# TensorE's attention products of the two duos placed on either side of the first turning, and some turnings given a bank of their own

## What was changed

Five things: (1) on TensorE the first duo's products stay ahead of the first turning, and the second duo's go behind it. (2) In a step that has no side job, or whose first is a "mean" or "sums", the second turning becomes a side job itself ("turn") and goes through the rotating banks instead of `psT`; the signal of copied turnings is one for each duo parity. (3) The division by row sums moves from GpSimd to VectorE in steps 7 to 9 and 32 to 36 of an image as well (not for the last image). (4) Where ScalarE copies the second turned duo, it does so ahead of the second duo's exponents; in step 22 of an image VectorE copies it. (5) VectorE copies the second turned duo behind the step's very first side job alone, not behind its own first side job, whichever that was; where that job is the key and query projection of pair 2, the copy goes between the job's two halves.

```diff
--- before.py
+++ after.py
@@ -151,6 +151,8 @@
 def plan():
 
     jobs = {g: [] for g in range(-SS, SS * B + ATTEND + 3)}
+
+    alone = {g: [("turn",) + divmod(2 * (g - TURN) + 1, STEPS)] for g in range(TURN, SS * B + TURN)}
     cluster = [cluster_jobs(img) for img in range(B)]
     attention = [attention_jobs(img) for img in range(B)]
     for g in jobs:
@@ -162,6 +164,8 @@
         for n in range(max(len(own), len(middle))):
             mixed += middle[n:n + 1] + own[n:n + 1]
         jobs[g] = lead + mixed + end
+        if not jobs[g] or jobs[g][0][0] in ("mean", "sums"):
+            jobs[g] = alone.get(g, []) + jobs[g]
     return jobs
 
 
@@ -169,7 +173,7 @@
 END = max(JOBS) + 1
 BY = {"qk": ("act", "dve", "dve"), "v": "act", "proj": "dve", "shift": "dve", "mean": "dve", "centres": "dve",
       "spread": "dve", "pixels": "dve", "feat": "act", "tok": "dve", "sums": "dve", "simT": "dve", "sumsT": "dve",
-      "agg": "dve", "gout": "dve", "out0": "dve"}
+      "agg": "dve", "gout": "dve", "out0": "dve", "turn": "turned"}
 
 
 def emptier(job):
@@ -195,7 +199,11 @@
 
 
 
-    return "dve" if g < SS * (B - 1) and CHUNKS <= g % SS < MINIMA[1] else "pool"
+
+    k = g % SS
+    if g >= SS * (B - 1):
+        return "pool"
+    return "dve" if MEAN0 <= k <= CENTRE + 1 or CHUNKS <= k < MINIMA[1] or k >= MEAN1 else "pool"
 
 
 
@@ -204,7 +212,7 @@
 
 def copier(g):
 
-    return "act" if g < SS * (B - 1) and CHUNKS <= g % SS < MEAN1 else "dve"
+    return "act" if g < SS * (B - 1) and CHUNKS <= g % SS < MEAN1 and g % SS != COSINES[1] - 1 else "dve"
 
 
 def for_scalar(g):
@@ -358,9 +366,12 @@
         s_rden = Signal("row_sums_inverted", SS)
         s_norm = Signal("probabilities_divided", SS)
         s_tr = Signal("probabilities_turned", STEPS)
-        s_trs = Signal("turned_probabilities_copied", STEPS)
+        s_trs = [Signal(f"turned_probabilities_copied_{n}", SS) for n in range(2)]
         s_av = Signal("attention_ready", 2 * NBAND)
         s_on = Signal("attention_copied", 3 * NBAND)
+
+        def turned_bank(img, d):
+            return psX[INDEX["turn", img, d] % 3] if ("turn", img, d) in INDEX else psT
 
         def probabilities(k):
 
@@ -643,7 +654,7 @@
             def copy_turned(img, d):
                 m = 256 * len(DUOS[d])
                 act.wait_ge(s_tr.sem, s_tr.at(img, d + 1))
-                nc.scalar.activation(probT[:, d % 2, 0:m], psT[0:KA, 0:m], ACT.Copy).then_inc(s_trs.sem, 1)
+                nc.scalar.activation(probT[:, d % 2, 0:m], turned_bank(img, d)[0:KA, 0:m], ACT.Copy).then_inc(s_trs[d % 2].sem, 1)
 
             def copy_attention(img, d):
 
@@ -748,11 +759,11 @@
 
                 for job in mine[0:1]:
                     empty(job)
-                for img, d in now[1:2]:
-                    exponent(img, d, 0)
                 if copier(g) == "act":
                     for img, d in turned[1:2]:
                         copy_turned(img, d)
+                for img, d in now[1:2]:
+                    exponent(img, d, 0)
                 for job in mine[1:2]:
                     empty(job)
                 for img, d in now[1:2]:
@@ -820,7 +831,7 @@
             def copy_turned(img, d):
                 m = 256 * len(DUOS[d])
                 dve.wait_ge(s_tr.sem, s_tr.at(img, d + 1))
-                nc.vector.tensor_copy(probT[:, d % 2, 0:m], psT[0:KA, 0:m]).then_inc(s_trs.sem, 1)
+                nc.vector.tensor_copy(probT[:, d % 2, 0:m], turned_bank(img, d)[0:KA, 0:m]).then_inc(s_trs[d % 2].sem, 1)
 
             def shift(img, g):
                 dve.wait_ge(s_rstd.sem, s_rstd.at(img, g + 1))
@@ -875,7 +886,7 @@
                     dve.wait_ge(s_chain.sem, s_chain.at(img, done + 7))
                     nc.vector.tensor_tensor(sims, won, wide(norms), ALU.mult).then_inc(s_won.sem, 1)
 
-            def empty(job):
+            def empty(job, amid=lambda: None):
                 dve.wait_ge(s_job.sem, INDEX[job] + 1)
                 kind, img = job[0:2]
                 ps = psX[INDEX[job] % 3]
@@ -892,6 +903,8 @@
                     else:
 
                         for e in range(2):
+                            if e == 1:
+                                amid()
                             dst = rows(kpad[64 * e:64 * e + 64, 1, :], WP)[:, PAD + QB * b:PAD + QB * b + QB, PAD:PAD + W]
                             last = nc.vector.tensor_scalar(dst, rows(ps[64:128, 0:BAND]), KBIAS(1)[64:128], None, ALU.add)
                         last.then_inc(done, 1)
@@ -1074,14 +1087,26 @@
                         dve.wait_ge(s_job.sem, INDEX[job] + 1)
                         chunk(job[2] + 2)
                 own = [job for job in JOBS[g] if emptier(job) == "dve" and job not in urgent]
-                for job in own[0:1]:
+                second = duos(g - TURN)[1:2] if copier(g) == "dve" else ()
+
+                def copy_second():
+                    for img, d in second:
+                        copy_turned(img, d)
+
+
+                early = [job for job in own if job == JOBS[g][0]]
+                if early and early[0][0] == "qk" and early[0][3] == 2:
+                    empty(early[0], copy_second)
+                else:
+                    for job in early:
+                        empty(job)
+                    copy_second()
+                late = [job for job in own if job not in early]
+                for job in late[0:1]:
                     empty(job)
-                if copier(g) == "dve":
-                    for img, d in duos(g - TURN)[1:2]:
-                        copy_turned(img, d)
                 if lay:
                     amid_jobs(*lay)
-                for job in own[1:]:
+                for job in late[1:]:
                     empty(job)
                 if lay:
                     after_jobs(*lay)
@@ -1103,7 +1128,13 @@
                 for _ in range(n):
                     mm_t(psS[0][:, 0:128], id_s[:, :], id_s[:, :])
 
+            def copied(img, d):
+                pe.wait_ge(s_trs[d % 2].sem, s_trs[d % 2].at(img, d // 2 + 1))
+
             def emptied(job):
+                if job[0] == "turn":
+                    copied(job[1], job[2])
+                    return
                 pe.wait_ge(s_emp[emptier(job)].sem, EMPTIED[job])
                 if job[0] == "qk" and job[3] == 2:
                     pe.wait_ge(s_two.sem, s_two.at(job[1], job[2] + 1))
@@ -1113,6 +1144,10 @@
                 if INDEX[job] >= 3:
                     emptied(ORDERED[INDEX[job] - 3])
                 ps = psX[INDEX[job] % 3]
+                if kind == "turn":
+
+                    turn(img, job[2])
+                    return
                 if kind == "qk":
                     b, k = job[2:]
                     pe.wait_ge(s_xband.sem, s_xband.at(img, b + 1))
@@ -1236,10 +1271,10 @@
                               start=True, stop=True)
                 last.then_inc(s_job.sem, 1)
 
-            def attend(img, step):
-                for d in (2 * step, 2 * step + 1):
+            def attend(img, *duos_now):
+                for d in duos_now:
                     units = DUOS[d]
-                    pe.wait_ge(s_trs.sem, s_trs.at(img, d + 1))
+                    copied(img, d)
                     four = units[0][2] < 2
                     b = units[0][0]
                     if d == FIRST[b]:
@@ -1284,15 +1319,20 @@
                 last.then_inc(s_scores.sem, 1)
 
             def turn(img, d):
-
                 pe.wait_ge(s_norm.sem, s_norm.at(img, d // 2 + 1))
-                if d or img:
-                    pe.wait_ge(s_trs.sem, s_trs.at(img, d))
+                alone = ("turn", img, d) in INDEX
+                if not alone and (d or img):
+
+                    before = divmod(STEPS * img + d - 1, STEPS)
+                    copied(*(before if ("turn",) + before not in INDEX else divmod(STEPS * img + d - 2, STEPS)))
+                ps = turned_bank(img, d)
                 for j in range(len(DUOS[d])):
                     for k in range(2):
-                        last = mm_t(psT[0:KA, 256 * j + 128 * k:256 * j + 128 * k + 128],
-                                    prob[:, (STEPS * img + d) % PROBS, j, KA * k:KA * k + KA], id_s[:, :])
-                last.then_inc(s_tr.sem, 1)
+                        one = mm_t(ps[0:KA, 256 * j + 128 * k:256 * j + 128 * k + 128],
+                                   prob[:, (STEPS * img + d) % PROBS, j, KA * k:KA * k + KA], id_s[:, :])
+                        if k == 0 and alone and j == len(DUOS[d]) - 1:
+                            one.then_inc(s_job.sem, 1)
+                one.then_inc(s_tr.sem, 1)
 
             pe.wait_ge(s_first.sem, 16 * len(FIRSTS))
             pe.wait_ge(s_init.sem, INITS)
@@ -1301,16 +1341,20 @@
                 if duos(g):
                     scores(*divmod(g, SS))
                 turned = duos(g - TURN)
-                if duos(g - ATTEND):
-                    attend(*divmod(g - ATTEND, SS))
+                attended = duos(g - ATTEND)
```

(11 more changed lines are left out.)

## The computation

```python
x = x + _L0_conv_ref(_gn(x), ...)      # clustering: 1x1 convs, cosines, sigmoid, argmax, mean, 1x1 conv
x = x + _L1_conv_ref(_gn(x), ...)      # neighbourhood attention
...
qkv = jnp.einsum('bcyx,oc->boyx', x, qkv_w) + qkv_b[None, :, None, None]
...                                     # 6 heads of 32 channels, keys and values padded by 3
attn = jnp.stack([jnp.einsum('bhdyx,bhdyx->bhyx', q, kp[..., window i]) for i in range(49)], axis=2)
attn = jax.nn.softmax(attn + bias, axis=2)
out = out + attn[:, :, i][:, :, None] * vp[..., window i]          # summed over i
out = jnp.einsum('bcyx,oc->boyx', out, proj_w) + proj_b[None, :, None, None]
```

## Where the time went without the edit

| what | value |
|---|---|
| time, median of 3 runs | 1000.28 us (999.34 to 1002.74) |
| the profiled execution, its time | 1000.66 us |
| its span on the slowest core | 998.9 us (cores 992.5 to 998.9) |
| TensorE matmuls, busy | 911.0 us (91%) |
| VectorE, ScalarE, GpSimd busy | 64%, 61%, 37% |
| chain that ended last | PE 74%, DVE 10%, ACT 7%, issue 5%, POOL 2% |
| granted TensorE clock of the cores, mean | 0.973 to 0.990 |

### Its profile

How to read it: one execution, slowest core, us unless ns; L and a number is a source line. 1 busy time by engine, 2 the same in 40 slices (tenths; PEclk the granted TensorE clock), 3 DMA queues, 4 the chain that set the end, 5 groups by cost and what they waited for, 6 DMA issues and landing times.

```text
span 998.9 us, 28586 instructions; the slowest of 8 cores (992.5 to 998.9 us)
## 1 busy us (share of the span) xinstructions
PE 911.0 (91%) x10800; PEld 613.7 (61%) x10800; DVE 635.4 (64%) x2202; ACT 606.0 (61%) x1990; POOL 366.7 (37%) x268
## 2 busy tenths in 40 slices
PE   2889888999999999999989899999999899999987
PEld 1666556666665756666665655676666666666654
DVE  5566468566766586755866677755776656666563
ACT  3272476656657477556668658565676556566673
POOL 4140025366522224267522222465632222233341
PEclk9999989999999899999999999999999899999998
DMA  7131302130140311221222132201112030311220
GB/s 178 33 80 32 70 15 60 27 82 8 47 104 17 85 50 54 53 46 36 53 59 56 44 83 67 54 15 40 33 36 65 15 91 25 76 55 48 60 47 29
DMA packets 58863, 53.16 MB, mean 53 GB/s; under 512 B 10196, under 2 KB 55960, under 8 KB 58728
## 3 DMA queue, kind: packets, MB, share of 16 engines
q1 hardware_dynamic: 57380, 50.64, 21.0%
q10 hardware_dynamic: 1348, 0.71, 0.3%
HBM read 31.11 MB, written 20.28 MB: 51 GB/s over the span
## 4 chain that ended last, share of the span: by engine, by line
PE 74%; DVE 10%; ACT 7%; issue 5%; POOL 2%; DMA 1%; ACTq 0%; DVEq 0%; POOLq 0%
PE bank L1293 14%; PE bank L1120 11%; PE bank L1177 10%; PE bank L1282 9%; PE bank L1134 8%; PE bank L1259 7%; PE bank L1128 7%; PE bank L1235 3%; ACT probT L646 3%; ACT sq L672 2%; DVE probT L823 2%; ACT prob L637 2%; DVE kpad L896 1%; DVE msc L815 1%; PE bank L1204 1%
## 5 line engine op out<-in xcount | busy, mean ns | idle before, releaser
L601 POOL TENSOR_TENSOR prob<-prob,rden 128x784 f32<-128x784 f32 x109 | 163.7, 1502 | 386.8 <-DVE rden L1061 386.8
L637 ACT ACTIVATE prob<-msc,nmx 128x196 f32<-128x196 f32 x588 | 263.5, 450 | 22.4 <-DVE nmx L815 11.4
L646 ACT ACTIVATE probT<-bank 112x512 f32<-112x512 f32 x211 | 125.1, 593 | 209.6 <-PE bank L1293 209.5
L815 DVE CUSTOM_DVE_ANT_0 msc<-bank,bmask 128x196 f32<-128x196 f32 x588 | 176.8, 356 | 70.8 <-PE bank L1282 69.2
L1293 PE MATMUL bank<-id_s,prob 128*112 128x128 f32 x1176 | 188.1, 283 | 25.3 <-ACT probT L646 21.4
L1293 PEld LDWEIGHTS bank<-id_s,prob 128*112 128x112 f32 x1176 | 126.8, 135 | 82.0 <-issue 62.9
L569 POOL TENSOR_TENSOR nrm<-nrm,nhalf 112x16 f32<-112x16 f32 x46 | 133.9, 2924 | 66.6 <-DVE nrm L1000 66.6
L1120 PE MATMUL bank<-xband,qk_s 96*128 96x448 f32 x336 | 140.9, 543 | 0.0
L1282 PE MATMUL bank<-kpad,qwin 32*64 32x196 f32 x2352 | 133.8, 338 | 0.8 <-DVE kpad L891 0.8
L1177 PE MATMUL bank<-wq,xtok 97*112 97x288 f32 x448 | 122.4, 412 | 3.4 <-ACT vst L700 1.7
L1259 PE MATMUL bank<-probT,vring 112*32 112x64 f32 (+1 forms) x4704 | 106.5, 224 | 18.8 <-DVE probT L823 13.3
(11 more groups left out here) (139 smaller groups left out, 1029.2 us busy)
## 6 DMA issues: line engine op xcount, KB each, us to landing
vring<-value_map SPq DMA_DIRECT2D x256, 73.5 KB
value_map<-vst SPq DMA_DIRECT2D x56, 168.0 KB
out<-xbuf SPq DMA_DIRECT2D x56, 168.0 KB, 2.1
xbuf<-in_x SPq DMA_DIRECT2D x12, 672.0 KB, 6.0
xbuf<-in_x SPq DMA_DIRECT2D x4, 336.0 KB, 7.5
mask_scratch<-in_table SPq DMA_DIRECT2D x48, 1.5 KB
wq<-in_w1t ACTq DMA_DIRECT2D x2, 192.0 KB
mask_scratch<-bmask SPq DMA_DIRECT2D x1, 294.0 KB
```

Of the source, the lines that this page charges most:

```text
L601: nc.gpsimd.tensor_tensor(four, four, rden[:, k % 2, :, None].broadcast_to([128, 4, NK]), ALU.mult)\
L637: last = nc.scalar.activation(prob[:, n % PROBS, j, 0:NK], msc[:, n % SCORED, j, :], ACT.Exp, bias=nmx[:, n % SCORED, j:j + 1], scale=-1.0 ...
L646: nc.scalar.activation(probT[:, d % 2, 0:m], psT[0:KA, 0:m], ACT.Copy).then_inc(s_trs.sem, 1)
L815: last = nc.vector.tensor_tensor_reduce(out=msc[:, n % SCORED, j, :], in0=psS[j][:, NK * (n % 2):NK * (n % 2) + NK], in1=bmask[:, pair, :] ...
```

## Measured

The kernel now needs 1.1% less time.

The changed kernel took 989.5 us (median of 4 runs, 988.94 to 992.83) against 1000.56 us before; the ratio is 0.9894, 95% interval 0.9866 to 0.9922. It is 11 us faster. Times here compare undisturbed runs alone, so for the experiments the ratio to the kernel before is given rather than a median.

What follows compares the result with a forecast made beforehand. TensorE, busy for 911.0 of 998.9 us, was taken to bound the kernel. Removed waits of 17, 9 and 2 us made 28 us; with half returning, 1000.3 - 14 = 986 us, range 977 to 996.

Steps and rivals of the forecast that it cites:

- the named waits: TensorE's waits for copies at second turnings and products, and for GpSimd's division at turnings: together 43.1 us before the change.
- 14 us net: Whole kernel: the gain left after half of the 28 us of removed waits returns, 1000.3 to 986 us.
- TensorE's instructions are unchanged: TensorE, busy 911.0 of 998.9 us, keeps its instructions; only the waits between them can be won.
- The split itself gives little for the products' waits: Outside steps with their own bank, the first turning waits for the same copy at the same place; no size given.
- 28 us of waits are removed, of which half return: TensorE's waits: 17, 9 and 2 us removed, half coming back as other waits and through VectorE's added divisions.
- the short steps of the last image: Steps mostly without jobs: ScalarE's exponents and copy take about TensorE's step, so removed waits become waits for maxima or probabilities.
- The discount of 14 us: Whole kernel: the half of the 28 us of removed waits that was expected to return.
- the 18.4 us: Products' waits for a copied duo, 13.3 us from VectorE and 5.1 from ScalarE; earlier copies should halve them, 9 us off.
- About 17 steps have no job in between: Second turning's 21.4 us wait: the other bank removes 13 us, the second duo's products cover most of 8; 17 us off.
- The faster division gives perhaps 2 us: Turnings' 3.3 us wait for GpSimd's division: the faster division was to take perhaps 2 us off.
- ScalarE's later exponents: Copying first, ScalarE idles; late exponents and VectorE's added divisions delay turnings: 1005 us; slower by over 0.3% had chance 0.06.

## Looking back

### Why the prediction was right in its number and wrong in its reasons

The forecast was 986 us (977 to 996), faster. Measured: 989.5 us, faster by 1.1%. The direction and the range hold, but two large terms were mis-stated, and that they cancel is luck: the named waits fell by 35 us where 14 us net were forecast, and a cost that had been put at nothing, 26 us more of TensorE's busy time, took up the surplus.

**The main cause of the outcome.** The change is two things of opposite sign. Its repairs (earlier copies, the moved division, a bank of its own for some turnings, a turning being the transposition of a duo's probabilities) make the kernel 2.6% faster: with the products of both duos put back together and all else kept it took 0.9742 of the time before, 974 us. The split of the products takes 15 us of that back: 989.5 us. On the kernel before, the split alone cost 20 us (1.0196).

**"TensorE's instructions are unchanged; what can be won are the waits between them."** This is the step that failed. The instructions are the same, their order is not, and their order has a price. TensorE's busy time was 903.2 us with the products together and 936.8 us with the split. In a step without waits and with a whole-array side job the split adds 0.33 us: 0.14 us because the products run as 16 and 16 instead of 32, 0.09 us at the turning that they now follow, 0.10 us at the side job that now follows them. Each product uses 32 of the array's columns, turnings and most side jobs nearly all of them (96 to 128). With the second run placed between the scores and the turning instead, only 0.14 us of a step remained (990 us in all, as its waits were not covered). Of 141 steps compared, 80 were 0.24 to 0.36 us longer with the split. The Trainium skill, "TensorEngine Tiling (Array Packing)", section Key Properties, says that changing the tiling mode drains the engine; by that rule a split between whole-array groups must cost in every step. The trace agrees for the steps without waits: 0.33 us for two changes more and 0.14 us for one. That the changes of tiling are the reason is argued from this: no run altered the tiling in a fixed order.

**"The split itself gives little for the products' waits, since the first turning now waits for the same copy at the same place."** Right for VectorE's copies on the kernel before: with the split alone, the 13.3 us of waits at the products became 14.8 us at the turning. With the repairs in place it is wrong: without the split the products waited 8.9 us for VectorE's copies and 2.5 us for ScalarE's, with it they hardly waited (0.5 us, most of it for a DMA), and the first turning waited 2.4 us for VectorE's. The second turning's waits fell too, from 12.6 to 3.4 us. As a whole TensorE's idle time is 51.2 us with the split and 68.7 us without, 17.5 us less. That is half of the 33.6 us of busy time it adds.

**"28 us of waits are removed, of which half return."** The waits it named fell by more, from 43.1 to 8.4 us. Little returned in the way it said. It expected the short steps of the last image to be held by ScalarE's exponents instead; they went from 3.40 to 2.71 us, and to 2.44 us with the products together. What ate the gain was TensorE itself. The discount of 14 us stood in, by its size alone, for a cost that was not seen.

**"The earlier copy on VectorE and ScalarE should halve the 18.4 us, 9 us off."** Right in mechanism, low in size: VectorE's new order alone took 13 us off (0.9865), the wait for its copy falling from 13.3 to 2.8 us. The copy had stood behind the emptying of a side job that TensorE filled only after the second turning. The turnings' wait for ScalarE's copy rose at the same time, 21.4 to 26.3 us. The other orders of copies, together with new signals and with the "mean" and "sums" jobs moved ahead of the second turning, bring a further 5 us (0.9816). None of these was run by itself, so ScalarE's share is not known.

**"About 17 steps have no job in between: at 0.78 us they make 13 of the 21.4 us, and there the other bank takes the wait away ... I take 17 us off."** As a count of waits this is nearly right: there are 16 such steps, and with the products together the second turning's wait for the copy of the first is 23.2 us with one bank and 12.6 us with the banks, 10.6 us less; with the split on top it is 3.4 us. As time it is wrong. The banks as a whole are worth 2 us by the ratios (0.9742 against 0.9763 without them, intervals that overlap) and 4 us by the lengths of all steps. Of the 16 steps five in the last image fell by 0.91 to 0.96 us, one by 0.6 us and one by 0.25 us, step 32 of the three other images fell by 0.70 us, and step 26 of those did not fall (the three others lie where the pipeline fills or empties). And step 33 of those grew by 1.13 us at equal clock: TensorE came to the second duo's products earlier and VectorE copied that duo later, so the wait for this copy rose from 0.19 to 1.32 us. That comparison also holds a change of order, as without the banks the "mean" job stood between the two turnings.

**"The faster division gives perhaps 2 us."** With the division put back on GpSimd, steps 9 and 33 grew by 2.5 us together, and the ratio went from 0.9763 to 0.9816, 5 us. The term was small and roughly right.

**"ScalarE's later exponents could make it slower, 1005 us."** This did not happen: waits for probabilities after the change are 2.2 us for VectorE's division and 0.4 us for GpSimd's. The way to a slower kernel was the split, and it was not among those weighed.

### What to carry to other kernels

When a change moves a group of matmuls between others of another tiling, count the changes of tiling in a step before and after, and read their price from the start-to-start times of the same group with different neighbours; here it was about 0.33 us in more than half of the steps, and a wait there had to be longer than that to be worth covering. Where several repairs come in one change, measure the one that moves a wait's cause alone: here moving one copy ahead of one job brought 13 us, as much as the whole change with its 11 us. A busy share that rises while the work stays the same is not a gain in density; compare busy microseconds, not percentages.

### What the runs showed of the hardware

Where nothing waits, the cost of an order repeats from image to image: the first turning, behind products, holds TensorE for 0.49 us ahead of a whole-array group and for 0.58 us ahead of the products; the second, behind a side job, for 0.44 us ahead of a whole-array group and for 0.53 us ahead of the scores; the projection for 1.51 us between turnings and 1.61 us after the products. The means of one matmul (224 and 225 ns for the products) hide this entirely: 4704 products at 224 ns would make 1054 us, and they covered 106.5 us, so each overlaps others.

Between the first steps and the last the granted clock fell almost only at one place, step 33 of an image, where TensorE waits for VectorE's copy, GpSimd's division or the normalised input. (With one bank it fell in step 26 on two of the eight cores, 9.66 against 7.98 us.) In the kernel with the products together, step 33 took 8.57 and 8.58 us in the first two images and 6.91 us in the third. Stages of its slowest core (start:end, length, busy time of PE, PEld, DVE, ACT and POOL, granted clock, DMA share, GB/s), of which the first two hold the long steps and the third the short one:

```profile
320.00:330.00 10.00, 8.57 (x121) 7.26 (x114) 8.38 (x35) 6.54 (x22) 0.69 (x1) 0.84 0.01 2
...
550.00:560.00 10.00, 8.57 (x97) 7.30 (x92) 7.81 (x30) 5.86 (x20) 0.69 (x1) 0.83 0.01 2
...
780.00:790.00 10.00, 8.57 (x137) 7.07 (x135) 8.45 (x35) 6.48 (x22) 0.69 (x1) 1.00 0.08 19
```

The idle time is the same 1.4 us in all three; in two of them the clock then stood at its lower level of 1.2 GHz for a part of the stretch, and the step was 1.7 us longer. So the wait of 1.4 us cost either 1.4 us or 3.1 us, which is part of the spread between cores and runs of one kernel. In the changed kernel TensorE idled for 1.4 us in step 33 as well, but in two parts of 0.7 us, and in its profiled execution the clock did not fall there on any of the eight cores.
